# Masking above the diagonal with spare contraction rows and 32-column products, moving sum copies, and reordering a routing stage

### What is the reference?

```python
# second layer: x is (2, 2048, 256); 16 heads of 16, 4 heads of keys and values
scores = jnp.einsum('bqhd,bkhd->bhqk', q, k) * scale
causal = jnp.tril(jnp.ones((S, S), dtype=bool))
scores = jnp.where(causal[None, None], scores, jnp.finfo(scores.dtype).min)
probs = jax.nn.softmax(scores, axis=-1)
attn = jnp.einsum('bhqk,bkhd->bqhd', probs, v).reshape(B, S, NH * HD)
x = x + jnp.einsum('bso,ho->bsh', attn, wo)
h = _rmsnorm(x, ln2_w).reshape(-1, HID)
logits = jnp.einsum('th,eh->te', h, gate_w)               # 8 experts
rprobs = jax.nn.softmax(logits.astype(jnp.float32), axis=-1)
topw, topi = jax.lax.top_k(rprobs, TOPK)                  # TOPK = 2
topw = topw / jnp.sum(topw, axis=-1, keepdims=True)
...                                                       # each token through its two experts, weighted by topw
```

### What does the change do?

The keys get 1e30 with a minus sign, and the queries ones, in three spare contraction rows: row 99 masks queries 0 to 31 of a tile against keys 32 to 127, and so on. The diagonal 128 columns of the scores become a product of their own over 102 rows; a mask product of 32 columns then covers each 32x32 square on the diagonal, and the rest of the columns follow as a product over 99 rows. ScalarE, not VectorE, copies the sums `pO` to SBUF. In the routing, experts are chosen on the logits, the two weights come from one exponential of their difference, the eight scatters of a beat run in a row before `root2`, and work of ScalarE and VectorE within a beat is reordered (squares before the norm of the next tiles, logits before the projection, the residual one beat later).

```diff
@@ stage6, GpSimd
+                pool.wait_ge(s.tile_pad, 3)
+                for b in range(1, 4):
+                    nc.gpsimd.memset(Kt[32 * b:32 * b + 32, :, ROWS + 3:ROWS + 3 + b], NEG).then_inc(s.tile_pad, 1)
+                    nc.gpsimd.memset(Qt[32 * b - 32:32 * b, :, :, ROWS + 2 + b:ROWS + 3 + b], 1.0).then_inc(s.tile_pad, 1)
                 pool.wait_ge(s.vv_init, 1)
-                pool.wait_ge(s.tile_pad, 3)
+                pool.wait_ge(s.tile_pad, 9)
@@ stage6, TensorE, pair
-                        for at in QUARTERS:
-                            last = nc.tensor.matmul(into[at:at + 32, lo:512], KT[0:ROWS + 3, par, kt * P + at:kt * P + at + 32],
-                                                    QT[0:ROWS + 3, par, h, 512 * c + lo:512 * c + 512], start=True,
-                                                    stop=not diag, tile_position=(0, at))
+                        after = lo + P if diag else lo
                         if diag:
                             for at in QUARTERS:
-                                last = nc.tensor.matmul(into[at:at + 32, lo:lo + P], identb[:, at:at + 32], mask_kq[:, :],
-                                                        start=False, stop=True, tile_position=(0, at))
+                                last = nc.tensor.matmul(into[at:at + 32, lo:after], KT[0:ROWS + 6, par, kt * P + at:kt * P + at + 32],
+                                                        QT[0:ROWS + 6, par, h, 512 * c + lo:512 * c + after], start=True,
+                                                        stop=False, tile_position=(0, at))
+                            for at in QUARTERS:
+                                last = nc.tensor.matmul(into[at:at + 32, lo + at:lo + at + 32], identb[:, at:at + 32],
+                                                        mask_kq[:, at:at + 32], start=False, stop=True, tile_position=(0, at))
+                        if after < 512:
+                            for at in QUARTERS:
+                                last = nc.tensor.matmul(into[at:at + 32, after:512], KT[0:ROWS + 3, par, kt * P + at:kt * P + at + 32],
+                                                        QT[0:ROWS + 3, par, h, 512 * c + after:512 * c + 512], start=True,
+                                                        stop=True, tile_position=(0, at))
                         last.then_inc(s.head_mm, 1)
@@ stage6, ScalarE (the same function leaves VectorE)
+                def chunk(k, n):
+                    act.wait_ge(s.pv, n)
+                    if k:
+                        act.wait_ge(s.o_mm, k)
+                    nc.scalar.copy(oS[:, :], pO[:, :]).then_inc(s.o_out, 1)
...
+                        if head is None and n and kt == 0:
+                            chunk(CH * gi + c - 1, n)
+                chunk(CH * NG - 1, len(STEPS))
@@ stage7, GpSimd
                 if beat >= 3:
-                    scatter(beat - 3, 0, 4)
+                    scatter(beat - 3, 0, 8)
                 if beat <= NQ:
                     root2(beat - 1)
-                if beat >= 3:
-                    scatter(beat - 3, 4, 4)
@@ stage7, ScalarE
-                    if j == 0 and 2 <= beat <= NQ + 1:
-                        exponential(beat - 2)
-                    if j == 0 and beat < NQ:
-                        normal(beat)
+                    if beat == 0:
+                        normal(0, 1 + 2 * j, 2 - j)
                 if 1 <= beat <= NQ:
                     squares(beat - 1)
+                if 1 <= beat < NQ:
+                    normal(beat)
+                if 2 <= beat <= NQ + 1:
+                    exponential(beat - 2)
@@ stage7, VectorE, choose
-                dve.wait_ge(s.ex, q + 1)
-                route.link(nc.vector.reduce_sum(red[:, 1, :], pr[:, :, :], AX.X))
-                route.link(nc.vector.reciprocal(red[:, 2, :], red[:, 1, :]))
-                route.link(nc.vector.tensor_tensor(lg[:, :, :], pr[:, :, :], bc(red[:, 2, :]), ALU.mult))
...
+                nc.vector.tensor_tensor(second[:, 0, :], top[:, :, 1], top[:, :, 0], ALU.subtract).then_inc(s.gap, 1)
...
+            def shares(q):
+                dve.wait_ge(s.ex, q + 1)
+                route.link(nc.vector.tensor_scalar(red[:, 3, :], second[:, 1, :], 1.0, None, ALU.add))
+                route.link(nc.vector.reciprocal(wts[:, :, 0], red[:, 3, :]))
+                route.link(nc.vector.tensor_tensor(wts[:, :, 1], second[:, 1, :], wts[:, :, 0], ALU.mult))
@@ stage7, VectorE, each beat
                 if 2 <= beat <= NQ + 1:
                     soften(beat - 2)
+                    choose(beat - 2)
                     records(beat - 2)
-                    choose(beat - 2)
+                    shares(beat - 2)
...
```

More of the change, by code:

```diff
@@ L1405, in turned_first @@
                                                Qt[:, h, tiles, :].rearrange("p t n -> p (t n)")).then_inc(query_sems[h], 16)
-                sp.wait_ge(s.tile_pad, 3)
+                sp.wait_ge(s.tile_pad, 9)
                 turned_first(SOON, (f.first_ready, 1), [(f.first_ready, 2 + h // 2) for h in range(GRP)], keys_first, queries_first)
@@ L1771, in exponential @@
                                          scale=SCALE).then_inc(s.head_exp, 1)
+                def chunk(k, n):
[3 more added lines that the diff above has]
+                    nc.scalar.copy(oS[:, :], pO[:, :]).then_inc(s.o_out, 1)
                 for h in range(GRP):
                     exponential(0, h)
-                for n in range(len(STEPS)):
+                for n, (gi, c, kt) in enumerate(STEPS):
                     extra = plan.beside[n]
@@ L1839, in beside @@
                                                 negate=True).then_inc(s.nmax, 1)
[L1841 to L1845, removed]
                 def chunk_put(k):
@@ L1865, in _ @@
                         chunk_put(k)
-                    if n and kt == 0:
-                        chunk(CH * gi + c - 1, n)
-                chunk(CH * NG - 1, len(STEPS))
                 chunk_put(CH * NG - 1)
@@ L1908, in stage7 @@
         lg = spent[:, 640:672].rearrange("p (g e) -> p g e", g=G)
-        pr = spent[:, 672:704].rearrange("p (g e) -> p g e", g=G)
+        second = spent[:, 672:672 + 2 * G].rearrange("p (k g) -> p k g", k=2)
         turned = sb("turned7", [P, E * REC], F32, ctx)
@@ L1944, in stage7 @@
                  "xl", "aT_mm", "aT_out", "proj", "x2", "square", "eps2", "rstd2", "hT_mm",
-                 "hT_out", "logits", "resid", "h", "soft", "ex", "tops", "indices", "route", "onehot", "priors", "share",
+                 "hT_out", "logits", "resid", "h", "soft", "gap", "ex", "tops", "indices", "route", "onehot", "priors", "share",
                  "ranks", "place", "slots", "total", "scattered", "acc_in", "wT_mm", "wT_out", "tab_chain", "tab_ready",
@@ L1956, in weights_in @@
             return range(sum(per[:beat]), sum(per[:beat + 1]))
-        CUT = 8
+        SPARE = 6
+        CUT = len(weights_in(0)) + sum(len(weights_in(beat)) for beat in range(1, SPARE + 1))
         def bank_of(n):
@@ L2072, in logits @@
                 if i % 2 == 0 and q >= 1:
-                    pe.wait_ge(s.soft, 2 * (q - 1) + 1)
+                    pe.wait_ge(s.soft, q)
                 if i % 2 == 0 and q >= 2:
@@ L2128, in route_pe @@
                 for j in range(2):
+                    if 1 <= beat <= NQ:
+                        logits(2 * (beat - 1) + j)
+                for j in range(2):
                     if beat < NQ:
                         project(2 * beat + j)
-                    if 1 <= beat <= NQ:
-                        logits(2 * (beat - 1) + j)
                     if j == 0:
@@ L2139, in route_pe @@
                 turn_weights(ws[3 * quarter:])
-                if beat == 3:
+                if beat == SPARE:
                     spare_tokens()
@@ L2156, in h_out, with normal @@
                 nc.scalar.copy(hT[:, i % 2], pH[:, :, :, :]).then_inc(s.hT_out, 1)
-            def normal(q):
+            def normal(q, first=0, count=G):
                 if q >= 1:
                     act.wait_ge(s.x2, G * q)
-                for t in range(G * q, G * q + G):
+                for t in range(G * q + first, G * q + first + count):
                     nc.scalar.activation(xl[:, t % G, :], x1[:, t, :], ACT.Identity, bias=v.norm1[:, 2, t:t + 1],
@@ L2174, in exponential @@
             def exponential(q):
-                act.wait_ge(s.soft, 2 * q + 2)
-                nc.scalar.activation(pr[:, :, :], pr[:, :, :], ACT.Exp).then_inc(s.ex, 1)
+                act.wait_ge(s.gap, q + 1)
+                nc.scalar.activation(second[:, 1, :], second[:, 0, :], ACT.Exp).then_inc(s.ex, 1)
             def weights_out(ns):
@@ L2200, in route_act @@
                                          scale=0.0).then_inc(s.pad_zero, 1)
+                if beat == LATE - 1:
+                    act.wait_ge(s.pads_known, 2)
+                    for e in range(1, E, 2):
```

(26 more changed lines are left out.)

### What did one profiled run look like?

One profiled execution on the slowest core, in us unless ns is written; L12 is line 12 of the kernel. 1 busy time (PEld: TensorE's weight loads), 2 busy tenths in 40 slices (PEclk: granted clock), 3 DMA queues, 4 the chain that ended last, 5 costly groups with the idle time before them and its releaser, 6 DMA issues. The chain is left out here.

```text
span 1679.2 us, 49865 instructions
## 1 busy us (share of the span) xinstructions
PE 1565.5 (93%) x19200; PEld 905.1 (54%) x19200; DVE 1164.2 (69%) x3143; ACT 934.3 (56%) x2069; POOL 571.0 (34%) x859
## 2 busy tenths in 40 slices
PE   7899997899999999999999999999994999999996
PEld 3367664444454554545545455545883555555554
DVE  5732688899989898998989989961873433444332
ACT  6034553246767777777777767777673333333331
POOL 2541237464515103030030300000575344454443
PEclk9999998889999999999999999999885999999999
DMA  5000000304040210403004040001576777777774
GB/s 169 1 7 20 1 2 7 64 3 66 3 66 4 51 18 4 65 3 66 3 3 66 4 66 4 3 3 30 157 259 234 125 130 130 128 128 133 128 126 71
DMA packets 253586, 107.07 MB, mean 64 GB/s; under 512 B 209760, under 2 KB 249192, under 8 KB 253352
## 3 DMA queue, kind: packets, MB, share of 16 engines
q1 hardware_dynamic: 234608, 80.63, 23.9%
q0 software_dynamic: 13392, 18.49, 6.1%
q10 hardware_dynamic: 5352, 4.76, 0.8%
HBM read 30.88 MB, written 23.67 MB: 32 GB/s over the span
## 5 line engine op out<-in xcount | busy, mean ns | idle before, releaser
L1770 ACT ACTIVATE prob<-pS 128x512 f32<-128x512 f32 (+1 forms) x1244 | 583.7, 545 | 213.5 <-PE pS L1649 119.3
L1829 DVE TENSOR_REDUCE mx<-pM 128x1 f32<-128x512 f32 x768 | 498.6, 685 | 42.2 <-PE pM L1605 39.8
L1605 PE MATMUL pM<-KT,QT 96*32 96x512 bf16 (+3 forms) x5120 | 464.6, 352 | 8.1 <-DMA QT<-Qt 5.0
L1644 PE MATMUL pS<-QT,KT 99*32 99x512 bf16 (+3 forms) x4976 | 424.7, 349 | 4.1 <-DMA QT<-mrow 3.7
L1664 PE MATMUL pO<-prob,VV 128*32 128x512 f32 (+3 forms) x2560 | 293.3, 528 | 22.0 <-ACT prob L1770 21.1
L2535 PE MATMUL bank<-w13T,QKV 128*128 x568 | 257.6, 597 | 16.7 <-ACT QKV L2562 16.7
L1825 DVE CUSTOM_DVE_ANT_0 junk<-pM,mask_row 128x128 bf16<-128x128 f32 (+1 forms) x480 | 229.5, 493 | 23.8 <-PE pM L1605 22.5
L1644 PEld LDWEIGHTS pS<-QT,KT 99*32 99x32 bf16 x4976 | 144.9, 96 | 166.8 <-ACT prob L1770 94.5
L1605 PEld LDWEIGHTS pM<-KT,QT 96*32 96x32 bf16 x5120 | 150.4, 97 | 144.4 <-issue 44.3
L2595 DVE TENSOR_TENSOR QKV<-QKV,bank 128x512 f32<-128x512 f32 x71 | 48.9, 688 | 233.4 <-issue 200.5
L1519 POOL CAST mpart<-mneg 128x16 bf16<-128x16 f32 x32 | 6.3, 196 | 600.9 <-DVE mneg L1837 600.9
(11 more groups left out here) (365 smaller groups left out, 2034.2 us busy)
## 6 DMA issues: line engine op xcount, KB each, us to landing
raw<-in_ffn_w_dram SPq DMA_DIRECT2D x48, 256.0 KB, 3.6
QKV<-queue SPq DMA_DIRECT2D x71, 136.0 KB, 2.5
out_dram<-x ACTq DMA_DIRECT2D x8, 512.0 KB, 4.6
x<-_attn_hidden_states_dram SPq DMA_DIRECT2D x14, 256.0 KB, 5.9
QKV<-QKV SPq DMA_TRANSPOSE x142, 3.2
QT<-mrow SPq DMA_DIRECT2D x128, 3.0 KB
out_dram<-QKV POOLq DMA_INDIRECT x71, 3.9
wc_s<-in_attn_Wc_dram SPq DMA_DIRECT2D x1, 1024.0 KB, 7.9
```

The source lines that it names most:

```text
L1605: last = nc.tensor.matmul(pM[at:at + 32, bank, j * w:j * w + w], QT[0:ROWS, par, h, qt * P + at:qt * P + at + 32], KT[0:ROWS, par, 512 * p ...
L1644: last = nc.tensor.matmul(into[at:at + 32, lo:512], KT[0:ROWS + 3, par, kt * P + at:kt * P + at + 32], QT[0:ROWS + 3, par, h, 512 * c + lo ...
L1770: nc.scalar.activation(prob[:, n % RING, h, lo:512], scores_at(p)[:, lo:512], ACT.Exp, scale=SCALE).then_inc(s.head_exp, 1)
L1829: nc.vector.reduce_max(mx[:, h, qt, part:part + 1], pM[:, plan.bank[item], 0:w], AX.X).then_inc(s.unit_max, 1)
```

### How long did it take before?

| what | value |
|---|---|
| median time of three runs | 1684.9 us |
| the profiled execution's own time | 1680.93 us |
| its span in the profile | 1679.2 us |
| TensorE (PE) busy in the span | 1565.5 us, 93% |
| VectorE (DVE), ScalarE (ACT), GpSimd (POOL) busy | 69%, 56%, 34% |
| mask products (L1649), recorded | 2004 of 128 columns, 121.7 us busy, 220 ns each |
| score products (L1644), recorded | 4976, 424.7 us busy, 349 ns each |
| copies of the sums by VectorE (L1845), 500 to 1100 us | 23, 683 ns each |

### What was expected?

The prediction took TensorE to set the attention's pace and the scatters the routing's end. From 1684.9 us it took 8 for the masks and 4 for the routing, with 0 for the copies: 1673 us, likely range 1660 to 1682.

### Did it help?

New time over old: 0.9878, so faster.

The changed kernel takes 1662.7 us (median of four runs, 1660.83 to 1664.56), the kernel before 1684.63 us in the runs beside it: a ratio of 0.9878 with a 95% interval of 0.9859 to 0.9897, some 22 us or 1.2% less. The profiled execution took 1661.88 us, its span is 1660.1 us.

The account below looks back on a forecast made before the run.

Parts of the forecast that it names:

- three terms of the sum: Attention masks 8 us less, attention sum copies 0, routing stage 4 us less; the expert stage was to stay.
- The sum copies leave VectorE, the second busiest, for ScalarE, which has room: 0.: Attention: moving the sum copies, 0.68 us each, from VectorE to ScalarE was to change the time by 0.
- Masks: 8 us less.: Attention: 512 mask groups cut to 32 columns save 0.015 to 0.02 us each; extra score products cost 1 or 2 us.
- Routing: 4 us less.: Routing stage: scatters start 1 or 2 us earlier and their waits shrink by 2 or 3 us.
- the scatters set the end: Routing stage: 64 scatters, one every 1.27 us, were taken to determine its end, running 98.8 us from 1187.4 to 1286.2.

### Why was the prediction right in sum and wrong in its parts?

The main cause of the measured gain is the place of the copy that takes the sums of a chunk of queries out of PSUM. With that copy alone moved, the kernel before went from 1684.0 to 1664.2 us; with it alone moved back, the changed kernel took 1681.2 us, where the kernel before took 1682.6. The kernel before made the copy on VectorE behind all the row maxima of a step. The first value products of the next chunk overwrite those sums, so TensorE stood still until the copy was over: in the trace before, the value products began 0.10 us behind the end of the copy at all 31 changes of a chunk, with 21.4 us of idle TensorE just ahead of them, and in the trace after 1.0 us of that is left. TensorE's idle time in the attention fell from 27.2 to 11.5 us with the copy alone moved.

- **Time and direction.** The forecast was 1673 us within 1660 to 1682, faster with a chance of 0.86. The kernel took 1662.7 us: inside the range, and faster, but by 22 us instead of 12. Two of the three terms of the sum were wrong, one of them in its sign: the copies, put at nothing, were worth more than the masks, and the routing cost time. That the sum came out inside the range is in part luck.
- **"The sum copies leave VectorE, the second busiest, for ScalarE, which has room: 0."** This is the step that failed. It weighed the copies by what they load an engine with, 0.68 us each, and found room on both sides; it left out that TensorE waits for each of them. They were worth 16.5 us of attention (809.3 to 792.7 or 792.8 us, in the two kernels that move them and keep the old masks) and 17.3 us with the new masks (801.9 to 784.6). Load isn't what counts: left on VectorE but after three fifths of the step's maxima, the copies gave 1661.7 us, as on ScalarE (1662.7), with VectorE busy for 14.6 us more. The sign was on the profile's page before: 22.0 us of idle TensorE ahead of the value products. It put 21.1 of them down to an exponential on ScalarE, and I read past it. Where value products of the trace before began at 767.65 us, the exponentials of their own step had been over since 764.52 and the copy since 767.55. The Trainium skill says in TensorE: Matmul & The Clock Gate, under "Architectural detail: the array is 16× 32×32, not 1× 128×128", that ScalarE's and VectorE's queues are strictly first in, first out. This trace agrees: the copy waits its turn behind the maxima and starts 1.8 us after the last sums that it needs (766.87 against 765.10).
- **"Masks: 8 us less."** The mechanism was right. A mask group of 32 columns takes 0.03 us of TensorE instead of the 0.06 of one of 128 columns. The prediction had estimated 0.04, from the time between a load's start and the start of its products, which the short groups hide in part. The busy time of TensorE in the attention fell by 10.3 to 11.5 us with the new masks, but its idle time grew by 2.8 to 3.3, so the attention got 7.5 to 8.1 us shorter. The six fills that the masks need, which the prediction had left out, take back some 2 us ahead of the attention. The kernel with copies and masks changed took 1658.6 us, the one with the copies alone 1664.2: 5.5 us for the masks, and the two intervals (0.9828 to 0.987 and 0.9861 to 0.9906) overlap slightly. The Trainium skill, on the same page under "Back-to-back issue gap", gives a floor of about 25 ns from one product of 1 to 64 columns to the next. This trace is near it between groups (28 to 30 ns), but the four products within a group, which run side by side, mostly start within 3 ns of one another.
- **"Routing: 4 us less."** It has the wrong sign. With the old routing put back the changed kernel took 1658.6 us instead of 1662.7 (intervals of the ratio 0.9828 to 0.987 and 0.9859 to 0.9897, which overlap slightly), and of two kernels that differ in the routing alone the one with the new routing was slower (1671.7 against 1664.2 us, 0.9916 to 0.9958 and 0.9861 to 0.9906, intervals apart). The step that failed is "the scatters set the end", with which an end of the scatters 4 us earlier would end the stage earlier. In the changed kernel's own trace the last scatter did start 4.7 us earlier, counted from the start of the stage, and the first expert product came at the same 135.3 us. In the four other traces with the new routing the expert product came at 138 to 140 us, while the three with the old one have 132 to 135 us. The chain of work that ends in the first expert product tells why: its last part runs through the scatters, up to the last one, in the three traces with the old routing, but in all five with the new one through the weight loads, their transposes and the padding rows, with no scatter in its last 40 us. Counted from the start of the stage, the last weight transpose ends at 116.5 to 118.7 us with the old routing and at 125.7 to 129.8 us with the new one, and the last scatter at 122.6 to 125.6 and 120.9 to 127.0 us.
- **What stays open.** Which part of the new routing makes the weights late isn't settled. In four of its five traces the weight transposes wait 5.1 to 6.0 us for ScalarE, which writes padding rows before its weight copies. But with these writes moved back behind the weight copies, the only part that was tried alone, the wait was gone and nothing was gained (1664.6 us). The scatters wait longer for their row numbers too, 8 to 13.3 us in the five traces with the new routing and 3.5 to 3.6 us in the three with the old one, but no scatter released the experts in those five. In three of the five, the chain goes through the eight scatters of a beat and the root computation that now stands behind them from about 24 to 63 us of the stage, so the new order of the scatters may be the cause; in the other two it doesn't, and no kernel tried that order alone. The granted clock of TensorE does not tell the two apart: over the first 118 us of the stage its mean is 0.82 to 0.86 with the old routing and 0.82 to 0.87 with the new one.

### What carries over to other kernels?

A copy that frees a buffer belongs in its engine's order soon enough behind the event that it waits for to be over when the buffer is next written, even if the engine is nearly full: 32 copies of 0.68 us were worth some 17 us by their place alone. Where the profile puts idle time of the bottleneck down to an engine, look at the timeline and see whether the work that the wait was for had already ended when the wait did, and what else had just ended. A stage with several chains (scatters, weight loads, padding rows) is not shortened by shortening one of them; measure it from its first operation to the first operation of the next stage.

### What did the runs show that was not expected?

- A group of four 32-column products side by side, each with weights of its own, takes 0.03 us from its start to the next group's, while the weight loads of the next group start with it (at 756.40, by the changed kernel's timeline) and are shown at 0.10 us long.
- The gains were nearly additive: the copies gave 16.5 us of attention with the old masks and 17.3 with the new ones, the masks 7.5 to 8.1 us with the new place of the copies and 7.4 (809.3 to 801.9) with the old one. Yet the new masks with the old place of the copies and the new routing took 1681.2 us, no clear gain over 1682.6. By that kernel's trace the masks won 7.4 us, and the fills (some 2 us) and the routing (140.1 us against 135.3 in the trace before) took back about as much.
- The stage ahead of the attention, which no kernel here changes, differs between traces: the attention's first GpSimd operation starts anywhere from 263.66 to 267.62 us. The granted clock goes with it: from 55 to 85 us its mean is 0.99 to 1.00 in the two traces that start at 263.7 and 263.9, and 0.90 to 0.93 in the six that start at 266.1 or later. No run shows what makes the clock differ there.
